# The order of SyncE's transfers in a unit of the attention stage

## The chip, the cores and the metric

The kernel runs on one core of one Trainium2 chip. The metric is the device time of one execution in microseconds, from the core's first to its last instruction and the little that lies around them.

## The reference

`x` is 8 sequences of 1024 tokens with 256 features. Six modulation rows per sequence (`sa, ca, ga, sb, cb, gb`) come from `silu(c) @ wmod`. Cut to what matters:

```
h = layernorm(x) * (1 + ca) + sa
q = h @ W_q ; latent = (h @ W_k + h @ W_v) @ W_down_kv
k = latent @ W_up_k ; v = latent @ W_up_v             # 16 heads of 16
scores = (q . k) / sqrt(256) * exp(-0.01 * |t_q - t_k|)
attn = softmax(scores) @ v
x = x + ga * (attn @ W_o)
h = layernorm(x) * (1 + cb) + sb
x = x + gb * ffn(h)     # silu(gate) * up, inputs and weights rounded in blocks of 16 to 8 levels
```

## The kernel before

The kernel has five stages. `setup_stage` and `project_stage` make the queries, keys and values and store them in DRAM, the queries and keys split into three bf16 parts each (`splits`). `attend_stage` is the one that is changed. `feed_setup_stage` and `feed_stage` do the output projection and the feed-forward part.

`attend_stage` works through 32 units, 8 sequences by 4 groups of 4 heads (`unit = UNITS * b + u`). In a unit, 16 steps (`g` from 0 to 15) go over two halves of 512 queries by 8 blocks of 128 keys. In each step TensorE makes the scores of one key block for 4 heads (L806, L811), ScalarE takes exponentials (L894), and two steps later TensorE multiplies by the values (L839). The decay with distance is built into two versions of the queries and keys, `low` and `up`, whose rows ("stacks": 6 products of bf16 parts, 96 partitions) are loaded for each unit by 12 DMAs of 128 KB each, each of which writes 16 partitions (`load_stack`, L487). Blocks on the diagonal take another way, through ScalarE (L902), GpSimd (L731 times the decay, L738 minus the shift) and ScalarE again (L908).

The softmax needs each row's maximum beforehand. So TensorE also makes the maximum tiles (L782), which VectorE reduces (L947), 8 steps ahead: in the first 8 steps of a unit those of the next unit, in the last 8 those of the unit after that. These read the `low` stacks, of which four buffers exist; `up` stacks and `v` have two. The maxima of a unit are turned and copied out at steps 9 and 10 (L974, L975), go into three more rows of the query stacks (`load_max_rows`, L615) and by way of DRAM into a broadcast to all partitions, the `shift` (L619, L625, 1 MB for each half of the queries).

The sums of the exponentials come out with the product by the values, in row 16 of each head's 32. For each half of the queries ScalarE copies the product out (L887; half 0 at step 9, half 1 at step 1 of the next unit), SyncE sends the sums to DRAM and back so that they lie on 128 partitions (`turn_sums`, L631, L633), VectorE takes reciprocals (`invert`, L981; half 0 at step 15, half 1 at step 10 of the next unit), SyncE sends these to DRAM and broadcasts them (`spread_inverse`, L638, L643), GpSimd multiplies (`normalise`, L744), and SyncE stores the output (`store_out`, L650, four DMAs of 32 KB).

All transfers of the stage are issued by SyncE from one queue in an order that `step` writes out by hand. SyncE waits on semaphores in that order too: for the engines whose data it moves or whose buffers it fills, and, in `turn_sums`, `spread_inverse` and `load_shift`, for its own store to DRAM before it reads the data back. One `step` before the change issues, in this order: after the unit's start (L487's first DMA waits for the exponentials of the unit before), the `low` stacks of the unit two on, the `up` stacks of the next unit, the shift of half 1, the next `v`, the inverse of half 0, the sums of half 1, the output stores, the sums of half 0 (of this unit), the maximum rows of the next unit, its shift of half 0, the inverse of half 1.

VectorE runs its program in order as well, so what stands behind `invert` waits with it:

```
                if g == 10 and unit > 0:
                    invert(unit - 1, 1)
                if g == 15:
                    invert(unit, 0)
```

Of the kernel before, what the change touches and what calls it, by code (L numbers as in the profile page):

```python
# [31 lines left out]
B, S, D = 8, 1024, 256  # L32
# [8 lines left out]
UNITS = H // UH  # L41
# [442 lines left out]
def load_stack(sp, t, dst, terms, b, u, version, loaded):  # L484

    for n, part in enumerate(terms):
        sp.dma_start(dst[n * HD:(n + 1) * HD],  # L487
                     t["splits"][b, version, part, u * UH * HD:(u + 1) * UH * HD, :].rearrange(
                         "(h d) s -> d h s", d=HD)).then_inc(loaded, 16)


def attend_stage(nc, ctx, t, w):
# [4 lines left out]
    STEPS = 16  # L497
# [13 lines left out]
    def sem(name):  # L511
        return st.enter_context(nc.semaphore(name))
# [43 lines left out]
    scores_ready, pv_done = sem("scores_ready"), sem("pv_done")  # L556
# [39 lines left out]
    def _(sp):  # L596
        sp.dma_start(diag_decay[:], t["diag_decay"]).then_inc(const_loaded, 16)

        def load_low(b, u):
            load_stack(sp, t, low[0][u], Q_TERMS, b, u, Q_LOW, low_loaded[u])  # L600
            load_stack(sp, t, low[1][u], K_TERMS, b, u, K_LOW, low_loaded[u])

        def load_up(b, u):
            load_stack(sp, t, up[0][u % 2], Q_TERMS, b, u, Q_UP, up_loaded[u % 2])
            load_stack(sp, t, up[1][u % 2], K_TERMS, b, u, K_UP, up_loaded[u % 2])

        def load_v(b, u):
            sp.dma_start(v[u % 2][:].rearrange("p k h c -> p k (h c)"), t["v"][b, u]).then_inc(v_loaded[u % 2], 16)

        def load_max_rows(unit, u):  # L610
            sp.wait_ge(max_turn_copied, 2 * (unit + 1))
            n = UH * TILES
            for q in (low[0][u], up[0][u % 2]):
                for i in range(3):
                    sp.dma_start(q[KROWS + i:KROWS + i + 1].rearrange("o h (c q) -> o (h c) q", q=P),  # L615
                                 max_turned[i * n:(i + 1) * n, :]).then_inc(max_rows_loaded, 16)
            if unit > 0:
                sp.wait_ge(shift_loaded[1], 16 * unit)
            sp.dma_start(t["max_whole"], max_whole[:]).then_inc(max_stored, 16)  # L619

        def load_shift(unit, hf):
            sp.wait_ge(max_stored, 16 * (unit + 1))
            if unit > 0:
                sp.wait_ge(diag_shifted, 2 * DIAG * (unit - 1) + DIAG * (hf + 1))
            sp.dma_start(shift[:, hf], t["max_whole"].rearrange("(h c) q -> h (c q)", c=TILES)[  # L625
                :, hf * HALF:(hf + 1) * HALF].unsqueeze(0).broadcast_to([P, UH, HALF])).then_inc(shift_loaded[hf], 16)

        def turn_sums(unit, hf):
            n = 2 * unit + hf
            sp.wait_ge(out_copied, n + 1)  # L630
            sp.dma_start(t["sums"][hf], out_t[HD:P:VW, n % OUTS, :]).then_inc(sums_stored[hf], 16)  # L631
            sp.wait_ge(sums_stored[hf], 16 * (unit + 1))
            sp.dma_start(sums[:, hf, :], t["sums"][hf].rearrange("h (a c) -> (h a) c", a=P // UH)  # L633
                         ).then_inc(sums_loaded[hf], 16)

        def spread_inverse(unit, hf):
            sp.wait_ge(inverted[hf], unit + 1)
            sp.dma_start(t["inverse"][hf].rearrange("h (a c) -> (h a) c", a=P // UH), inverse[:, hf, :]  # L638
                         ).then_inc(inverse_stored[hf], 16)
            if unit > 0:  # L640
                sp.wait_ge(out_normal[hf], unit)
            sp.wait_ge(inverse_stored[hf], 16 * (unit + 1))
            sp.dma_start(inverse_rows[:, hf, :], t["inverse"][hf].unsqueeze(1).broadcast_to(  # L643
                [UH, VW, HALF])).then_inc(inverse_loaded[hf], 16)

        def store_out(unit, hf):
            b, u, n = unit // UNITS, unit % UNITS, 2 * unit + hf
            sp.wait_ge(out_normal[hf], unit + 1)
            for h in range(UH):
                sp.dma_start(t["attn_t"][b, u * UH + h, :, hf * HALF:(hf + 1) * HALF],  # L650
                             out_t[h * VW:h * VW + HD, n % OUTS, :]).then_inc(out_stored[n % OUTS], 16)

        def step(b, u, last):
            unit = UNITS * b + u
            if unit > 0:

                sp.wait_ge(exp_done, SCORE_TILES * unit)
                sp.wait_ge(diag_copied, 2 * DIAG * unit)
            if not (last and u >= UNITS - 2):
                load_low(b if u < 2 else b + 1, (u + 2) % UNITS)  # L660
            if not (last and u == UNITS - 1):
                load_up(b if u < UNITS - 1 else b + 1, (u + 1) % UNITS)
            if unit > 0:
                load_shift(unit, 1)
                sp.wait_ge(pv_done, STEPS * unit)
            if not (last and u == UNITS - 1):
                load_v(b if u < UNITS - 1 else b + 1, (u + 1) % UNITS)
            if unit > 0:
                spread_inverse(unit - 1, 0)
                turn_sums(unit - 1, 1)  # L670
                if unit > 1:
                    store_out(unit - 2, 1)
                store_out(unit - 1, 0)
            turn_sums(unit, 0)
            if not (last and u == UNITS - 1):
                load_max_rows(unit + 1, (u + 1) % UNITS)
                load_shift(unit + 1, 0)
            if unit > 0:
                spread_inverse(unit - 1, 1)


        load_up(0, 0)
        load_v(0, 0)
        load_low(0, 1)
        load_max_rows(0, 0)
        load_shift(0, 0)
        load_shift(0, 1)
# [5 lines left out]
        for dst, src in ((w["wdn"][:], t["w_down"].rearrange("(k p) n -> p k n", p=P)),  # L693
# [2 lines left out]
                         (w["wgu"][LAST_I:P, full, :], t["w_up"][0:P - LAST_I, :]),  # L696
                         (w["wgu"][:, full + 1:GC, :], t["w_up"][P - LAST_I:FF, :].rearrange("(k p) n -> p k n", p=P))):
            sp.dma_start(dst, src).then_inc(weights_loaded, 16)
        for u in range(UNITS):
            step(0, u, False)  # L700
        for b in range(1, B - 1):
            for u in range(UNITS):
                step(b, u, False)
        for u in range(UNITS):
            step(B - 1, u, True)
        turn_sums(UNITS * B - 1, 1)
        spread_inverse(UNITS * B - 1, 0)
        spread_inverse(UNITS * B - 1, 1)
# [914 lines left out]
```

## Time and profile before

| | us |
|---|---|
| median of 2 runs | 2910.53 |
| runs | 2895.27, 2925.8 |
| the profiled execution | 2906.44 |
| span of the profiled execution | 2904.6 |

The span is the time from the first to the last instruction; durations below come from that one execution, and times are counted from the start of its span. The attention stage runs from about 350 to 2216 us. Names such as L487 are lines of the kernel before. SPq is SyncE's queue of issued DMAs: its time column is the time that issuing took, not the transfer, and a gap behind an issue is a wait of SyncE. PE is TensorE, DVE VectorE, ACT ScalarE, POOL GpSimd.

### The profile page before, as it was taken

What the parts mean: (1) busy time and instruction counts of PE and PEld (TensorE: products, weight loads), DVE (VectorE), ACT (ScalarE), POOL (GpSimd) and SP (SyncE); (2) the same over time, 40 slices, a digit from 0 to 9 for tenths busy, and PEclk for the clock granted to TensorE, in tenths of its full rate; (3) what the DMA queues carried; (4) which work ended last, traced back from release to release, by engine and by line L of the source; (5) the groups of instructions that cost most, each with busy time, mean ns of one, the idle gap of its engine ahead of it and who ended that gap; (6) DMA issues with size and microseconds to landing.
All of it is one profiled execution on the core that took longest, in us unless ns stands there. A gap on an engine that the chain in (4) does not pass through costs nothing. (4 is left out here: it accounts for less than half of the span.)

```text
span 2904.6 us, 40929 instructions
## 1 busy us (share of the span) xinstructions
PE 2545.5 (88%) x12710; PEld 1048.5 (36%) x12710; DVE 2187.4 (75%) x4371; ACT 1652.9 (57%) x3240; POOL 1328.0 (46%) x1121
## 2 busy tenths in 40 slices
PE   5888689997988989898898888888886799999998
PEld 3333213322322322232232222223212466666665
DVE  5889687876776767677676667667772799999997
ACT  3666427876877777677687767767773122222221
POOL 3566623533533443453353344334442465655654
PEclk8676559998999999899999989999987799999999
DMA  4777965675675577467567656765720111111110
GB/s 151 255 246 246 248 140 92 136 133 101 122 136 109 115 121 129 109 122 139 104 121 122 123 103 117 119 123 113 126 63 21 49 41 44 43 41 42 42 36 17
DMA packets 282952, 323.93 MB, mean 112 GB/s; under 512 B 55664, under 2 KB 183408, under 8 KB 282608
## 3 DMA queue, kind: packets, MB, share of 16 engines
q1 hardware_dynamic: 273520, 312.93, 50.1%
q10 hardware_dynamic: 9216, 8.39, 0.9%
q8 instruction: 102, 1.67, 0.3%
q14 instruction: 114, 0.93, 0.1%
HBM read 234.17 MB, written 85.46 MB: 110 GB/s over the span
## 5 line engine op out<-in xcount | busy, mean ns | idle before, releaser
L947 DVE CUSTOM_DVE_ANT_0 unread<-max_ps,toeplitz_sb 128x1024 bf16<-128x1024 f32 x1024 | 1220.4, 1221 | 295.6 <-PE max_ps L782 291.3
L894 ACT ACTIVATE probs<-score_ps 128x512 f32<-128x512 f32 (+1 forms) x2048 | 1078.9, 586 | 446.5 <-PE score_ps L811 356.7
L782 PE MATMUL max_ps<-k_low,q_low 96*128 96x512 bf16 x2048 | 749.7, 408 | 205.4 <-DVE row_max L947 184.6
L839 PE MATMUL pv_ps<-probs,v 128*32 128x512 f32 x4096 | 569.9, 630 | 0.9 <-ACT probs L908 0.9
L731 POOL TENSOR_TENSOR diag<-diag,diag_decay 128x512 f32<-128x512 f32 x256 | 331.3, 1294 | 314.2 <-ACT diag L902 300.2
L744 POOL TENSOR_TENSOR out_t<-out_t,inverse_rows 128x512 f32<-128x512 f32 x64 | 83.0, 1296 | 763.8 <-DMA inverse_rows<-inverse_dram 761.2
L806 PE MATMUL score_ps<-q_up,k_up 99*128 99x512 bf16 (+3 forms) x1280 | 415.9, 326 | 18.2 <-ACT probs L894 16.6
L811 PE MATMUL score_ps<-q_low,k_low 99*128 99x512 bf16 (+3 forms) x1280 | 425.5, 334 | 5.9 <-ACT probs L894 4.8
L782 PEld LDWEIGHTS max_ps<-k_low,q_low 96*128 96x128 bf16 x2048 | 201.8, 101 | 388.6 <-DVE row_max L947 289.1
L738 POOL TENSOR_TENSOR diag<-diag,shift 128x512 f32<-128x512 f32 x256 | 331.8, 1296 | 21.0 <-DMA shift<-max_whole_dram 1.0
L1346 PE MATMUL gu_ps<-wgu_t,turned 128*128 128x512 f32 (+1 forms) x768 | 316.7, 562 | 0.8 <-DVE hid L1498 0.8
L806 PEld LDWEIGHTS score_ps<-q_up,k_up 99*128 99x128 bf16 x1280 | 124.2, 97 | 485.5 <-ACT probs L894 423.4
L346 POOL TENSOR_TENSOR parts<-rest,parts 128x512 bf16<-128x512 f32 x128 | 172.8, 1369 | 109.1 <-ACT parts L461 107.5
L811 PEld LDWEIGHTS score_ps<-q_low,k_low 99*128 99x128 bf16 x1280 | 128.7, 101 | 251.7 <-ACT probs L894 181.8
L902 ACT ACTIVATE diag<-side_ps 128x512 f32<-128x512 f32 x256 | 161.8, 632 | 73.8 <-PE side_ps L823 73.8
L981 DVE RECIPROCAL inverse<-sums 128x16 f32<-128x16 f32 x64 | 16.0, 250 | 245.5 <-DMA sums<-sums_dram 245.5
L1319 PE MATMUL fdown_ps<-wd_g,hid_t 128*128 128x256 f32 (+1 forms) x768 | 191.4, 391 | 5.1 <-DVE y_out L1512 4.0
L1346 PEld LDWEIGHTS gu_ps<-wgu_t,turned 128*128 128x128 f32 x768 | 142.5, 192 | 142.8 <-issue 124.8
L1378 ACT ACTIVATE silu<-gu_ps 128x704 f32<-128x704 f32 x64 | 48.5, 757 | 251.8 <-PE gu_ps L1346 251.8
L908 ACT ACTIVATE probs<-diag 128x512 f32<-128x512 f32 x256 | 170.0, 664 | 7.7 <-POOL diag L738 7.7
L1319 PEld LDWEIGHTS fdown_ps<-wd_g,hid_t 128*128 128x128 f32 (+1 forms) x768 | 140.3, 191 | 47.1 <-issue 27.3
L1371 ACT ACTIVATE turned<-fturn_ps 128x256 f32<-128x256 f32 x64 | 24.6, 385 | 219.2 <-PE fturn_ps L1336 219.2
(152 smaller groups left out, 2918.9 us busy)
## 6 DMA issues: line engine op xcount, KB each, us to landing
shift<-max_whole_dram SPq DMA_DIRECT2D x64, 1024.0 KB, 6.5
splits<-parts SPq DMA_DIRECT2D x128, 384.0 KB, 2.7
q_low<-splits SPq DMA_DIRECT2D x192, 128.0 KB, 6.0
k_low<-splits SPq DMA_DIRECT2D x192, 128.0 KB, 9.1
q_up<-splits SPq DMA_DIRECT2D x192, 128.0 KB, 10.6
k_up<-splits SPq DMA_DIRECT2D x192, 128.0 KB, 13.5
v_padded<-v_out SPq DMA_DIRECT2D x64, 256.0 KB, 3.7
v<-v_padded SPq DMA_DIRECT2D x32, 512.0 KB, 19.9
```

The source lines that it names most:

```text
L346: nc.gpsimd.tensor_tensor(parts[:, n % RING, 2, :], rest[:, n % RING, :], parts[:, n % RING, 1, :], ALU.subtract).then_inc(low_ready, 1)
L731: nc.gpsimd.tensor_tensor(diag[:, g % 2], diag[:, g % 2], diag_decay[:].unsqueeze(1).broadcast_to([P, UH, P]), ALU.mult).then_inc(diag_dec ...
L738: nc.gpsimd.tensor_tensor(diag[:, g % 2], diag[:, g % 2], shift[:, hf, :, at:at + P], ALU.subtract).then_inc(diag_shifted, 1)
L782: mm = pe.matmul(max_ps[:, i % 2, half * HALF:(half + 1) * HALF], low[0][u][0:KROWS, h, qb * P:(qb + 1) * P], low[1][u][0:KROWS, h, half * ...
L806: mm = pe.matmul(score_ps[:, i % 2, 0:turn - q0], up[1][u % 2][:, h, ks], up[0][u % 2][:, h, q0:turn], start=True, stop=True)
L811: mm = pe.matmul(score_ps[:, i % 2, turn - q0:HALF], low[1][u][:, h, ks], low[0][u][:, h, turn:q1], start=True, stop=True)
L839: mm = pe.matmul(pv_ps[h * VW:(h + 1) * VW, :], v[u % 2][:, kb, h, :], probs[:, g % PROBS, h, :], start=(kb == 0), stop=(kb == TILES - 1))
L894: nc.scalar.activation(probs[:, g % PROBS, h, first:end], score_ps[:, i % 2, first:end], ACT.Exp).then_inc(exp_done, 1)
L908: nc.scalar.activation(probs[:, g % PROBS, :, at:at + P], diag[:, g % 2], ACT.Exp).then_inc(diag_exp_done, 1)
L947: nc.vector.tensor_tensor_reduce(unread[:, i % 2, :], max_ps[:, i % 2, :], toeplitz[:, at:at + S], 1.0, -3.0e38, ALU.mult, ALU.max, row_ma ...
L1319: mm = pe.matmul(down_ps[:, 0:D], hid_t[i % 2][0:rows, c, :], w["wd_g"][0:rows, b, c, :], start=(c == 0), stop=(c == IC - 1))
L1346: mm = pe.matmul(gu_ps[:, c:min(c + HALF, GU)], turned[i % 2][:, k, :], w["wgu_t"][:, k, c:min(c + HALF, GU)], start=(k == 0), stop=(k == ...
```

## The change

Only SyncE's program in `attend_stage` is changed, and in it the order in which `step` issues its transfers. The inverse of half 0, the shift of half 1 and the sums of half 1 come first, then the next unit's `up` stacks and `v`, then the output stores, the sums of half 0, the maximum rows, the shift of half 0 and the inverse of half 1 as before; the `low` stacks come last, and those of the unit three on, not two. `low` of unit 2 is now loaded ahead of the loop. The three loops over `step` become one; all other engines' programs are as before.

```diff
-        def step(b, u, last):
-            unit = UNITS * b + u
+        def step(unit):
+            nonlast = unit < UNITS * B - 1
             if unit > 0:
                 sp.wait_ge(exp_done, SCORE_TILES * unit)
                 sp.wait_ge(diag_copied, 2 * DIAG * unit)
-            if not (last and u >= UNITS - 2):
-                load_low(b if u < 2 else b + 1, (u + 2) % UNITS)
-            if not (last and u == UNITS - 1):
-                load_up(b if u < UNITS - 1 else b + 1, (u + 1) % UNITS)
+                spread_inverse(unit - 1, 0)
+                load_shift(unit, 1)
+                turn_sums(unit - 1, 1)
+            if nonlast:
+                load_up((unit + 1) // UNITS, (unit + 1) % UNITS)
+                if unit > 0:
+                    sp.wait_ge(pv_done, STEPS * unit)
+                load_v((unit + 1) // UNITS, (unit + 1) % UNITS)
+            if unit > 1:
+                store_out(unit - 2, 1)
             if unit > 0:
-                load_shift(unit, 1)
-                sp.wait_ge(pv_done, STEPS * unit)
-            if not (last and u == UNITS - 1):
-                load_v(b if u < UNITS - 1 else b + 1, (u + 1) % UNITS)
-            if unit > 0:
-                spread_inverse(unit - 1, 0)
-                turn_sums(unit - 1, 1)
-                if unit > 1:
-                    store_out(unit - 2, 1)
                 store_out(unit - 1, 0)
             turn_sums(unit, 0)
-            if not (last and u == UNITS - 1):
-                load_max_rows(unit + 1, (u + 1) % UNITS)
+            if nonlast:
+                load_max_rows(unit + 1, (unit + 1) % UNITS)
                 load_shift(unit + 1, 0)
             if unit > 0:
                 spread_inverse(unit - 1, 1)
+            if unit + 3 < UNITS * B:
+                load_low((unit + 3) // UNITS, (unit + 3) % UNITS)
...
         load_low(0, 1)
+        load_low(0, 2)
         load_max_rows(0, 0)
```

SyncE at the start of a unit in the middle of the loop, before. `q_low`, `k_low`, `q_up` and `k_up` are stacks, `inverse_dram` and `sums_dram` the small tables in DRAM, `shift` the broadcast maximum, `attn_t` the output:

```order
L487 DMA q_low<-splits 16x4x1024 x6
L487 DMA k_low<-splits 16x4x1024 x6
L487 DMA q_up<-splits 16x4x1024 x6
L487 DMA k_up<-splits 16x4x1024 x6
L625 DMA shift<-max_whole_dram 128x4x512
L608 DMA v<-v_padded 128x1024
L638 DMA inverse_dram<-inverse 128x16
L643 DMA inverse_rows<-inverse_dram 128x1x512
L631 DMA sums_dram<-out_t 4x512
L633 DMA sums<-sums_dram 128x16
L650 DMA attn_t<-out_t 16x512 x8
```

The same place now:

```order
L638 DMA inverse_dram<-inverse 128x16
L643 DMA inverse_rows<-inverse_dram 128x1x512
L625 DMA shift<-max_whole_dram 128x4x512
L631 DMA sums_dram<-out_t 4x512
L633 DMA sums<-sums_dram 128x16
L487 DMA q_up<-splits 16x4x1024 x6
L487 DMA k_up<-splits 16x4x1024 x6
L608 DMA v<-v_padded 128x1024
L650 DMA attn_t<-out_t 16x512 x8
```

The inverse, the shift and the sums stand ahead of the next unit's stacks, and the output stores stand right behind `v`.

SyncE at the end of a unit and the start of the next one, before:

```order
L625 DMA shift<-max_whole_dram 128x4x512
L638 DMA inverse_dram<-inverse 128x16
L643 DMA inverse_rows<-inverse_dram 128x1x512
L487 DMA q_low<-splits 16x4x1024 x6
L487 DMA k_low<-splits 16x4x1024 x6
L487 DMA q_up<-splits 16x4x1024 x6
```

And now:

```order
L625 DMA shift<-max_whole_dram 128x4x512
L638 DMA inverse_dram<-inverse 128x16
L643 DMA inverse_rows<-inverse_dram 128x1x512
L487 DMA q_low<-splits 16x4x1024 x6
L487 DMA k_low<-splits 16x4x1024 x6
L638 DMA inverse_dram<-inverse 128x16
```

The `low` stacks follow the same inverse broadcast as before, but behind them comes the next unit's inverse store and no second set of stacks.

## Rows read from the trace of the kernel before

**Rows 1.** Waits, 560 to 2095 us: who waited for whom; total us, times, longest.

```profile
ACT probs L894 <- PE score_ps L811: 333.6, 276, 10.7
...
DVE inverse L981 <- DMA sums<-sums_dram: 204.4, 27, 11.5
...
POOL diag L738 <- DMA shift<-max_whole_dram: 1.0, 2, 0.8
```

**Rows 2.** SyncE's own waits, 517 to 2091 us.

```profile
SPq L642 <- DMA inverse_dram<-inverse: 603.3, 56, 19.7
...
SPq L608 <- PE pv_ps L839: 34.0, 21, 5.5
SPq L625 <- DMA max_whole_dram<-max_whole: 33.8, 28, 2.7
SPq L487 <- ACT probs L894: 7.1, 20, 0.6
```

**Rows 3.** Timeline of SyncE in one unit: start, us of issuing, what.

```profile
1238.23 3.88 SPq L487 DMA_DIRECT2D q_low<-splits  x6
...
1272.40 0.59 SPq L643 DMA_DIRECT2D inverse_rows<-inverse_dram  x1
...
1277.74 0.32 SPq L633 DMA_DIRECT2D sums<-sums_dram  x1
...
1283.52 0.34 SPq L633 DMA_DIRECT2D sums<-sums_dram  x1
...
1290.14 0.39 SPq L625 DMA_DIRECT2D shift<-max_whole_dram  x1
1290.57 0.50 SPq L638 DMA_DIRECT2D inverse_dram<-inverse  x1
1295.76 0.58 SPq L643 DMA_DIRECT2D inverse_rows<-inverse_dram  x1
1296.44 2.76 SPq L487 DMA_DIRECT2D q_low<-splits  x6
```

**Rows 4.** Timeline of SyncE: starts of the first, one middle and the last circle.

```profile
455.22 0.38 SPq L625 DMA_DIRECT2D shift<-max_whole_dram  x1
464.03 2.68 SPq L487 DMA_DIRECT2D q_low<-splits  x6
...
1187.89 2.76 SPq L487 DMA_DIRECT2D q_low<-splits  x6
...
1215.13 0.58 SPq L643 DMA_DIRECT2D inverse_rows<-inverse_dram  x1
...
2090.90 2.76 SPq L487 DMA_DIRECT2D q_up<-splits  x6
```

**Rows 5.** Timeline of SyncE at the stage's end, where its queue is quiet.

```profile
2200.99 0.43 SPq L638 DMA_DIRECT2D inverse_dram<-inverse  x1
2202.56 0.56 SPq L643 DMA_DIRECT2D inverse_rows<-inverse_dram  x1
2203.16 0.48 SPq L638 DMA_DIRECT2D inverse_dram<-inverse  x1
2207.60 0.56 SPq L643 DMA_DIRECT2D inverse_rows<-inverse_dram  x1
```

**Rows 6.** Stretches while stacks load: busy by engine, clock, DMA share, GB/s last.

```profile
466.00:478.00 12.00, 11.71 (x83) 4.21 (x82) 9.61 (x17) 11.25 (x24) 9.05 (x8) 1.00 1.09 135
1190.00:1206.00 16.00, 15.71 (x99) 4.67 (x98) 12.95 (x23) 14.25 (x29) 7.88 (x7) 1.00 1.06 196
1240.00:1252.00 12.00, 11.71 (x83) 4.20 (x83) 9.61 (x17) 11.26 (x24) 10.29 (x9) 1.00 1.04 140
```

**Rows 7.** Timeline of VectorE: reciprocals at steps 15, 10 and 15, unit 2.

```profile
518.58 0.25 DVE L981 RECIPROCAL inverse<-sums 128x16 f32<-128x16 f32 x1
...
551.65 0.25 DVE L981 RECIPROCAL inverse<-sums 128x16 f32<-128x16 f32 x1
...
565.96 0.25 DVE L981 RECIPROCAL inverse<-sums 128x16 f32<-128x16 f32 x1
```

More of the change, by code:

```diff
@@ L698, in _ @@
             sp.dma_start(dst, src).then_inc(weights_loaded, 16)
[L699 to L705, printed above, removed]
+        for unit in range(UNITS * B):
+            step(unit)
         turn_sums(UNITS * B - 1, 1)
```

## The prediction

> **What bounds the kernel now.** I read the waits of the engines first, then SyncE's own waits, then SyncE's timeline of one unit. In the attention stage the reader is to see one chain of waits [rows 1]: VectorE stands 27 times, 204.4 us in all, ahead of the reciprocal of the sums (L981); behind that instruction its maxima (L947) stand, so TensorE gets no free bank for its maximum tiles, and ScalarE's exponentials wait for scores for 333.6 us, up to 10.7 us at once. It looks as if VectorE's wait were the bound. But SyncE's waits [rows 2] say whose clock runs: over 28 units it waited 603.3 us for its own inverse stores and 33.8 us for the store of the maxima, and only 34.0 us for TensorE and 7.1 us for ScalarE. SyncE issues everything in one order and stops at each store whose result it reads back, and what it stops for is its own queue. Its timeline [rows 3] shows the circle of one unit, 1238.23 to 1296.44. The stacks go out first; an inverse store of 8 KB, issued behind them, lets SyncE go on only at 1272.40; then the sums of half one make their trip, the output stores go out, the sums of half zero, the maximum rows, the broadcast maximum, the second inverse. From 464.03 to 2090.90 there are 29 such circles [rows 4], 1626.9 us, 56.1 us each (50.3 us in the one from 1187.89 to 1238.23). The engines alone need less: the one unit in which no wait for sums is shown took 565.96 - 518.58 = 47.4 us [rows 7]. So SyncE with its queue is the bound, and VectorE's wait is only where the engines notice it.
>
> **The change part by part.** No transfer is removed or added; VectorE, ScalarE, TensorE and GpSimd keep their instructions. So the new time follows from SyncE's circle, added up anew. Its pieces first.
>
> An inverse store takes 1.57 us on a quiet queue (2200.99 to 2202.56) and 4.44 us right behind an inverse broadcast (2203.16 to 2207.60) [rows 5]; so the broadcast of 256 KB holds the queue for 2.9 us. Behind a broadcast maximum the store takes 5.19 us (1290.57 to 1295.76) [rows 3], 3.6 us over the quiet trip, and the maximum was issued 0.43 us ahead: 4.0 us. From the inverse broadcast (1272.40) to the next stacks (1296.44) are 24.0 us here and 23.1 us in the unit before (1215.13 to 1238.23) [rows 3, 4]; I take their mean, 23.6. That leaves 56.1 - 23.6 = 32.5 us as the mean from the first stack to the inverse broadcast (34.2 us in this unit). Off it come 3.3 us for the inverse broadcast ahead of the stacks and the start, 4.0 us for the broadcast maximum, 0.8 us for landing: 24.4 us for 24 stack DMAs of 128 KB and V of 512 KB, 3.67 MB, or 150 GB/s. At that rate twelve stack DMAs hold the queue for 10.5 us and V for 3.5 us. The rate is not steady: 140 GB/s in one unit, 196 in another, 135 in the first, which started from a quiet queue [rows 6]. This spread is the largest unknown.
>
> The new circle, from the first stack of unit three on:
> - stacks of unit three on, with the inverse store of half zero behind them: 3.3 + 10.5 + 0.8 = 14.6 us;
> - inverse broadcast, broadcast maximum, sums of half one out: 5.3 us today without the maximum (1272.40 to 1277.74), and 4.0 us for it: 9.3 us;
> - sums back, then the next unit's stacks, V and the eight output stores, and the sums of half zero behind all of them: 0.4 + 0.9 to start, 10.5 + 3.5 + 1.7 (256 KB of output at the same 150 GB/s) + 0.8 = 17.8 us. SyncE's issues here are 21 at 0.46 us (2.76 us for six in the row of 2090.90 [rows 4]), 9.7 us, and lie inside the data; the output stores wait for GpSimd's products (L744), whose inverse rows go out ahead of the stacks;
> - sums back, maximum rows, maximum out and broadcast, inverse of half one: as today, 1283.52 to 1296.44: 12.9 us.
>
> Sum 54.6 us against 56.1. What is saved is the output stores' issue, which now runs while data moves, less their own data and one more start of the queue. Five stops for a round trip remain, as before, and SyncE still makes them one after the other.
>
> What becomes of the waits. The sums of half one are there 14.6 + 9.3 + 2 = 25.9 us after the first stack, and VectorE wants them 33 us into its unit (518.58 to 551.65) [rows 7]: the wait of 204.4 us goes. It does not become time, since the circle is still 7 us longer than the engines' 47.4. What is late next is the end of the circle: the maximum rows land some 48 us after the first stack, the broadcast maximum of the next unit some 53 us. TensorE's first scores of a unit then wait for the rows, or GpSimd's subtraction (L738), which today waits for its maximum 1.0 us in all [rows 1], waits for the maximum. I cost this at nothing beside the circle, because it is the circle.
>
> The first stack of the loop now goes out at the end of step 0, right behind the broadcast maximum of 455.22, at about 455.6 instead of 464.03 [rows 4]: 8.4 us once. In the last two units no stacks of unit three on are left; there the engines set the pace as they do now, and I move nothing. The extra stack load ahead of the loop (12 DMAs) lies beside the 32 first maximum tiles; without that cover it would cost 10.5 us once. The loop's end in place of 2090.90 is 455.6 + 29 x 54.6 = 2039.0, so 51.9 us earlier. The profiled execution took 2906.4 us (span 2904.6, and 1.8 around it; the median of the runs shown is 2910.5, 4 us above): 2906.4 - 51.9 = 2854.5, say 2855 us.
>
> Bounds of the unknown rate, over all 3.67 MB: at 135 GB/s it takes 27.2 us, the circle 57.4, the loop ends at 2120.2: 29 us slower, 2936 us. At 196 it takes 18.7 us, the circle 48.9, the loop ends at 1873.7: 217 us faster, 2689 us. I take 150, the mean over 29 circles, because the stacks of unit three on keep the same transfers ahead of them.
>
> The rows show slow stacks (135 to 196 GB/s with the DMA engines busy throughout [rows 6]) beside a broadcast maximum that moves 1 MB in 4.0 us, about 260 GB/s. The Trainium skill (SBUF — State Buffer, section "Door 1: The DMA port swizzle") says that bandwidth depends on how many of the 16 ports the partitions reach, four neighbouring partitions sharing one. A stack DMA writes 16 partitions: 4 ports, a quarter of the page's 435 GB/s, an estimated 109. By that rate 3.67 MB would take 33.7 us, the circle 63.9 and the kernel 3124 us. The slowest row stands at 135, above it, so the rule alone is not the price.
>
> **The rivals.**
> - The named wait is the bound. Then units run at 47.4 us, and 29 x 8.7 = 252 us and the 8 us of the start go: about 2646 us. For it: the large wait itself and the unit of 47.4 us. Against it: SyncE waits for no engine to speak of, and its circle would have to shrink by 9 us though all its stops remain. 6 in 100.
> - Shorter drains run faster. With the stacks in two lots the mean rate could rise to 175 GB/s: 21.0 us, circle 51.2, loop end 2040 - 29 x 3.4, about 1940, some 151 us faster: 2756 us. For it: 196 GB/s happens with the same transfers. Against it: the second lot starts behind nothing but the 8 KB of sums. 24 in 100.
> - Slower: each lot starts from a quiet queue and runs like the first unit's. At 135 GB/s that is 2936 us. It decides as soon as the mean rate is under 140 GB/s (circle 56.4: 56.1 and the 0.3 us a circle that the early start pays), and is slower by 2% under 130 GB/s (circle 58.4). For it: the 135 GB/s row is the one that started from quiet; the change adds such a start to each unit, that of the next unit's stacks. Against it: the first lot still follows an inverse broadcast. 16 in 100, of which 9 beyond 2%.
>
> **How the numbers follow.** The forecast (circle 53.5 to 56.3 us) has the remaining 54 in 100. About 2% (58 us) is what a measurement of this kernel can tell from no change; that is a circle of 54.4, inside the forecast's own span, so I give 14 of its 54 to faster and 40 to within. Faster: 6 + 24 + 14 = 44; within: 40 + 7 = 47; slower: 9. The forecast's own range is 2823 to 2904 us. The range for 8 in 10 leaves out the first rival, the fastest drains and the slower end: 2710 to 2932 us.
>
> **What would show each step.** Right: VectorE's wait at L981 nearly gone in the units; waits of ScalarE and TensorE of some 7 us a unit still there, now at a unit's start; GpSimd waiting at L738 for the broadcast maximum; SyncE's circle 54 to 56 us with waits for its own stores and hardly any for engines. Wrong: a circle of 48 us with SyncE waiting for ScalarE's exponentials at L487 or its successor (then the engines bound it); rates of the stacks outside 140 to 160 GB/s in the windows of the two lots; a wait of SyncE for copies of the output ahead of the sums (L631), which I take as none.

## The result and the profile after

The changed kernel takes 2853.6 us (median of 11 runs, 2838.3 to 2877.8) against 2908.7 us of the kernel before (10 runs, 2895.3 to 2925.8): a ratio of 0.980 with an interval of 0.977 to 0.984. The forecast was 2855 us. The profiled execution took 2857.0 us with a span of 2855.2, against 2906.4 before: 49.4 us less. In the attention stage's code, lines of the engines other than SyncE now stand 5 lower (L947 is L942, L738 is L733, L981 is L976); SyncE's helpers keep their lines.

The waits of the engines after, 560 to 2050 us, as in [rows 1]:

```profile
DVE unread L942 <- PE max_ps L777: 397.2, 431, 5.4
...
ACT probs L889 <- PE score_ps L806: 246.9, 313, 6.7
POOL diag L733 <- DMA shift<-max_whole_dram: 210.8, 28, 10.8
...
PE score_ps L806 <- DMA q_up<-max_turned: 88.2, 24, 6.4
...
DVE inverse L976 <- DMA sums<-sums_dram: 7.9, 7, 1.9
```

VectorE's wait for the sums fell from 204.4 to 7.9 us. In its place GpSimd waits 28 times for the broadcast maximum (1.0 us in all before) and TensorE 24 times for the maximum rows, 88.2 us. ScalarE still stands for scores up to 6.7 us at once. The wait has moved from the middle of a unit to its start, where the end of SyncE's circle meets the next unit.

SyncE's own waits after, 500 to 2040 us, as in [rows 2]:

```profile
SPq L642 <- DMA inverse_dram<-inverse: 424.3, 55, 13.2
SPq L633 <- DMA sums_dram<-out_t: 355.7, 56, 8.4
SPq L625 <- DMA max_whole_dram<-max_whole: 29.4, 29, 1.7
...
SPq L638 <- ACT probs L889: 1.7, 3, 1.1
SPq L608 <- PE pv_ps L834: 1.5, 5, 0.5
```

SyncE waits 809 us for its own stores and about 4 us for engines; its wait for TensorE (34.0 us before) is gone too. It is more clearly the bound than before. Part of its waiting has moved from the inverse stores to the sums, for which it waited less before (517 to 2091 us, as in [rows 2]):

```profile
SPq L633 <- DMA sums_dram<-out_t: 145.3, 56, 4.3
```

SyncE's timeline after: the start of the first circle, one whole circle, the start of the last lot of `low` stacks, and the last inverse store of the stage, which answers to 2203.16 in [rows 5]:

```profile
456.46 3.27 SPq L487 DMA_DIRECT2D q_low<-splits  x6
...
1224.04 2.88 SPq L487 DMA_DIRECT2D q_low<-splits  x6
...
1241.07 0.59 SPq L643 DMA_DIRECT2D inverse_rows<-inverse_dram  x1
1241.76 0.43 SPq L625 DMA_DIRECT2D shift<-max_whole_dram  x1
1242.23 0.54 SPq L631 DMA_DIRECT2D sums_dram<-out_t  x1
1250.00 0.33 SPq L633 DMA_DIRECT2D sums<-sums_dram  x1
...
1256.47 3.67 SPq L650 DMA_DIRECT2D attn_t<-out_t  x8
...
1266.65 0.33 SPq L633 DMA_DIRECT2D sums<-sums_dram  x1
...
1278.80 2.81 SPq L487 DMA_DIRECT2D q_low<-splits  x6
...
1989.88 2.82 SPq L487 DMA_DIRECT2D q_low<-splits  x6
...
2153.22 0.48 SPq L638 DMA_DIRECT2D inverse_dram<-inverse  x1
```

From 456.46 to 1989.88 there are 28 circles of 54.8 us in the mean (52.0 to 57.5); 54.6 were predicted, and 56.1 measured before [rows 4]. The next circle ends at 2045.71, 45.2 us ahead of 2090.90 [rows 4]. The last row stood at 2203.16 before [rows 5], so 49.9 us were gained by the stage's end: the last two units took 107.5 us in place of 112.3. The rest of the program kept the gain. The four pieces, as means from the trace (the circle at 1224.04 has 17.0, 8.9, 16.7 and 12.2 us):

| piece, up to | predicted us | measured us (lowest to highest) |
|---|---|---|
| inverse broadcast of half 0 (L643) | 14.6 | 16.9 (13.1 to 19.4) |
| sums of half 1 back (L633) | 9.3 | 9.0 |
| sums of half 0 back (L633) | 17.8 | 16.5 |
| the next stacks (L487) | 12.9 | 12.4 |

The first piece is 2.3 us longer than in the sum, and the others are 2.1 us under it. The stretches of the two lots (a lot is a set of stack DMAs issued together, here twelve) in the circle at 1224.04 show where; the columns are as in [rows 6], DMA share and GB/s last:

```profile
1226.50:1236.50 10.00, 10.00 (x57) 3.37 (x55) 7.22 (x12) 8.66 (x19) 7.04 (x6) 0.85 1.07 143
1236.50:1240.00 3.50, 3.50 (x20) 0.89 (x18) 2.54 (x5) 2.72 (x6) 0.00 (x0) 1.00 0.30 59
1250.50:1262.50 12.00, 12.00 (x83) 4.33 (x84) 9.97 (x20) 10.07 (x21) 5.12 (x4) 1.00 1.01 142
1262.50:1265.00 2.50, 2.50 (x28) 1.32 (x24) 2.02 (x5) 2.50 (x7) 1.75 (x2) 1.00 0.84 277
```

While stacks load, all DMA engines are busy and move 142 or 143 GB/s. The low lot ends in a tail of 3.5 us with a DMA share of 0.30 at 59 GB/s, and the inverse store behind it lets SyncE go on only at 1241.07. In the up lot V and the output stores stand behind the stacks; they run at 277 GB/s, and there is hardly a tail. Over the 28 low lots behind the first one the time from the last half microsecond with a DMA share of 0.8 to the broadcast is 4.5 us (3.6 to 5.4; 2.3 in the first lot); in 27 up lots the same time to the read of the sums is 1.8 us (1.3 to 2.6).

The reciprocals of VectorE in the same unit and the next, as in [rows 7] (steps 10, 15, 10 and 15):

```profile
1254.42 0.23 DVE L976 RECIPROCAL inverse<-sums 128x16 f32<-128x16 f32 x1
1268.78 0.25 DVE L976 RECIPROCAL inverse<-sums 128x16 f32<-128x16 f32 x1
1308.88 0.23 DVE L976 RECIPROCAL inverse<-sums 128x16 f32<-128x16 f32 x1
1323.24 0.25 DVE L976 RECIPROCAL inverse<-sums 128x16 f32<-128x16 f32 x1
```

From step 10 to 15 VectorE needs 14.36 us, nearly as in [rows 7] (14.31). From step 15 to step 10 it takes 40.1 us instead of 33.1: the 7.0 us over the engines' pace lie there, at the start of the unit.

### The profile page after: what moved, and what is told of

The parts are those of the page before. It is cut to its first block and busy times, and to the rows that moved or that the text cites. A ratio compares the mean times of both kernels' runs of the same rounds, so it can differ in the third digit from the quotient of the medians.

```text
span 2855.2 us, 40928 instructions
## 1 busy us (share of the span) xinstructions
PE 2542.8 (89%) x12710; PEld 1051.0 (37%) x12710; DVE 2201.2 (77%) x4371; ACT 1657.4 (58%) x3240; POOL 1331.5 (47%) x1121
## 5 line engine op out<-in xcount | busy, mean ns | idle before, releaser
L942 DVE CUSTOM_DVE_ANT_0 unread<-max_ps,toeplitz_sb 128x1024 bf16<-128x1024 f32 x1024 | 1221.3, 1222 | 435.2 <-PE max_ps L777 430.2
L806 PE MATMUL score_ps<-q_low,k_low 99*128 99x512 bf16 (+3 forms) x1280 | 426.2, 335 | 99.9 <-DMA q_up<-max_turned 88.2
L733 POOL TENSOR_TENSOR diag<-diag,shift 128x512 f32<-128x512 f32 x256 | 333.6, 1303 | 228.6 <-DMA shift<-max_whole_dram 210.8
L834 PEld LDWEIGHTS pv_ps<-probs,v 128*32 128x32 f32 x4096 | 82.1, 110 | 136.2 <-issue 129.0
```

Of the source, the lines that this page charges most:

```text
L733: nc.gpsimd.tensor_tensor(diag[:, g % 2], diag[:, g % 2], shift[:, hf, :, at:at + P], ALU.subtract).then_inc(diag_shifted, 1)
L806: mm = pe.matmul(score_ps[:, i % 2, turn - q0:HALF], low[1][u][:, h, ks], low[0][u][:, h, turn:q1], start=True, stop=True)
L834: mm = pe.matmul(pv_ps[h * VW:(h + 1) * VW, :], v[u % 2][:, kb, h, :], probs[:, g % PROBS, h, :], start=(kb == 0), stop=(kb == TILES - 1))
L942: nc.vector.tensor_tensor_reduce(unread[:, i % 2, :], max_ps[:, i % 2, :], toeplitz[:, at:at + S], 1.0, -3.0e38, ALU.mult, ALU.max, row_ma ...
```

## The experiments

The theory: SyncE's serial circle (bulk drains and round trips, one after the other) sets the unit's length, and the change shortened it by the issue of the output stores less what these move. The first rival: VectorE's named wait was the bound. The second: the order itself, with the small transfers first, was the gain, whoever issues the output stores.

The kernels were run on two chips, e1, e4, e5 and e6 on one and the rest on the other; each ratio is to the kernel before on the same chip. "Unit" is the time from the first to the last store of the maxima (L619 or its successor) in the profile, over its 31 spacings; by it the kernel before has 55.78 us (398.6 to 2127.7) and the changed one 54.24 (397.7 to 2079.1), both from the execution of the section above. A unit comes from one profiled execution, a median from all runs.

| kernel | median us | ratio (interval) | unit us |
|---|---|---|---|
| e1_late_invert | 2934.4 | 1.002 (0.998 to 1.006) | 57.14 |
| e4_after_short_up | 2653.2 | 0.905 (0.899 to 0.910) | 47.66 |
| e5_low_two_ahead | 2840.7 | 0.968 (0.961 to 0.975) | 53.69 |
| e6_interleaved | 2652.5 | 0.905 (0.899 to 0.910) | 47.81 |
| e2_before_pool_stores | 2790.8 | 0.955 (0.949 to 0.962) | 52.47 |
| e3_after_pool_stores | 2819.4 | 0.964 (0.958 to 0.970) | 52.89 |
| e7_after_again | 2863.8 | 0.980 (0.972 to 0.988) | 54.40 |
| e8_low_two_ahead_again | 2854.5 | 0.976 (0.970 to 0.982) | 54.33 |

### The named wait alone: e1_late_invert

The kernel before, with the reciprocal of half 1 four steps later, where its sums are there:

```diff
-                if g == 10 and unit > 0:
+                if g == 14 and unit > 0:
                     invert(unit - 1, 1)
```

> The kernel before, with one edit: VectorE's reciprocal of the sums of half one stands at step 14 instead of step 10, where the sums have long landed, so its wait goes; SyncE's order stays as before. Theory (SyncE's circle is the bound): the 204 us of waits at the reciprocal go, the circle stays at 55.5 to 56.5 us and the time within 1% of the kernel before (2885 to 2930 us); the engines then wait elsewhere, for the maximum rows or the broadcast maximum. Rival (VectorE's wait is the bound): about 7 us a unit over 29 units go, some 2705 us.

The time is that of the kernel before, within 0.7%. The unit of 57.14 us lies above the 55.5 to 56.5 that were expected, but its profiled execution was the longest of ten (2946.7 us). The waits of the engines and of SyncE in it, 560 to 1850 us, in two views:

```profile
POOL out_t L744 <- DMA inverse_rows<-inverse_dram: 644.2, 33, 31.2
...
DVE unread L947 <- PE max_ps L782: 416.4, 392, 9.5
ACT probs L908 <- POOL diag L738: 175.8, 43, 8.5
...
POOL diag L738 <- DMA shift<-max_whole_dram: 59.7, 23, 4.2
```

```profile
SPq L642 <- DMA inverse_dram<-inverse: 502.1, 45, 20.7
SPq L633 <- DMA sums_dram<-out_t: 114.5, 45, 4.4
SPq L608 <- PE pv_ps L839: 39.0, 18, 3.9
```

No wait of VectorE for the sums stands there any more. ScalarE now stands for 175.8 us behind GpSimd's diagonal blocks. SyncE waits for its inverse store as before. The 204.4 us were a place, not a cost; the first rival falls.

### A shorter circle: e4_after_short_up

The changed kernel; from unit 2 on, the `up` stacks get one product of six (two DMAs in place of twelve), and TensorE's wait for them counts the fewer DMAs:

```diff
-                load_up((unit + 1) // UNITS, (unit + 1) % UNITS)
...
+                    load_stack(sp, t, up[0][u % 2], Q_TERMS[:1], b, u, Q_UP, up_loaded[u % 2])
+                    load_stack(sp, t, up[1][u % 2], K_TERMS[:1], b, u, K_UP, up_loaded[u % 2])
```

> The kernel after, with less to load: from unit 2 on, only the first of the six products of the up stacks is loaded, 2 DMAs instead of 12 (the other five keep the rows of units 0 and 1, so the scores of the upper part are only roughly those of the reference). Nothing that an engine does changes. Theory (SyncE's circle is the bound): the circle loses 10 x 128 KB at 150 GB/s, 8.7 us, and would be 46 us, below the engines' 47.4; so the engines bind, units of 47.4 to 48.5 us, 29 x 6.3 to 7.4 us less: 2640 to 2670 us, and SyncE begins to wait for ScalarE's exponentials. Rival (with VectorE's wait gone the engines are the bound already): no change, 2854 us within 1%.

The time fell into the range that was expected. The unit is 47.66 us, the engines' pace of 47.4 [rows 7]. SyncE's waits for engines and the busy times of the stretch 560 to 1850 us:

```profile
SPq L631 <- ACT out_t L887: 31.0, 21, 3.9
...
SPq L638 <- ACT probs L894: 1.9, 4, 1.0
```

```profile
560.00:1850.00 1290.00, 1281.55 (x8332) 433.87 (x8329) 1067.39 (x1957) 1109.55 (x2233) 628.77 (x493) 1.00 0.55 114
```

TensorE is busy for 1281.55 of 1290 us: the engines bound it here. Of where SyncE would notice that, the expectation was wrong: it waits for ScalarE's copy of the output ahead of the sums (L631), not for the exponentials (1.9 us). With transfers shortened and no instruction of an engine touched, the ratio falls from 0.980 to 0.905; so the transfers of the circle bound the changed kernel.

### Where the low stacks stand: e5_low_two_ahead and its repeat

The changed kernel, with the `low` stacks of the unit two on right ahead of the `up` stacks, so that there is one lot again, now behind the small transfers:

```diff
+            if unit + 2 < UNITS * B:
+                load_low((unit + 2) // UNITS, (unit + 2) % UNITS)
             if nonlast:
                 load_up((unit + 1) // UNITS, (unit + 1) % UNITS)
...
-            if unit + 3 < UNITS * B:
-                load_low((unit + 3) // UNITS, (unit + 3) % UNITS)
```

> The kernel after, with the low stacks loaded as before the change: two units ahead, right ahead of the up stacks; the inverse, the shift and the sums still come first. Theory (the circle is a sum of drains and stops, whatever their order): inverse store behind its own broadcast 4.4 us, then 9.3, then one drain of both stacks, V and stores 28.3, then 12.9: 54.9 us, against 54.8 after; plus the 8 us of the early first stack: 2850 to 2890 us. Rival (the earlier load of the low stacks is what paid): the time of the kernel before, 2895 to 2925 us. Rival (the order of the sums alone pays, the stacks at the end cost): below 2840 us.

> The order with the low stacks two units ahead and ahead of the up stacks, beside the kernel after on one chip. Its circle was 54.0 us in its first profile and 54.8 in the kernel after. Theory (the low stacks' place at the end of the circle brings nothing, and one drain of both saves a stop): 0.5 to 1.5% below the kernel after. Rival (the difference was one between chips): equal to the kernel after within 0.4%.

It ran at 0.968, under the 2850 us expected at the least, and at 0.976 when repeated, beside 0.980 (0.972 to 0.988) for the changed kernel on that chip; the three intervals overlap. The repeat is 0.3% below the changed kernel, inside the 0.4% of its rival and short of the 0.5% of its theory. A gain of the one lot over the two is not shown, and neither is one of loading `low` three units ahead. The waits of e5_low_two_ahead, 560 to 1850 us, SyncE's and then the engines':

```profile
SPq L633 <- DMA sums_dram<-out_t: 252.7, 47, 8.0
SPq L642 <- DMA inverse_dram<-inverse: 196.0, 48, 5.5
SPq L631 <- ACT out_t L881: 170.9, 40, 7.9
```

```profile
PEld max_ps L776 <- DMA k_low<-splits: 108.8, 24, 7.6
PE max_ps L776 <- DMA k_low<-splits: 101.7, 24, 7.3
```

SyncE's waits for its own stores shrink by more than it gains: it reaches the sums early and waits for ScalarE, while TensorE waits 24 times for the low stacks, up to 7.3 us. So two units ahead is too late for low stacks that stand behind the small transfers; that three units ahead is what lets them stand last follows from this, but was not run by itself.

### Output stores off SyncE: e2_before_pool_stores and e3_after_pool_stores

The same edit in the kernel before and in the changed one: GpSimd issues the output stores behind its product.

```diff
-                store_out(unit - 1, 0)
...
             if unit > 0:
                 normalise(unit - 1, 0)
+                store_out(unit - 1, 0)
```

> The kernel before, with the output stores issued by GpSimd right behind its products, not by SyncE. Theory (SyncE's circle is the bound, and the 3.7 us in which it issued the eight stores with nothing else moving are what the change saved most of): the circle goes from 56.1 to some 52.5 us and the time by 29 x 3.6 = 104 us, a ratio of 0.955 to 0.975 to the kernel before. Rival (the stores' issue is hidden beside other work): ratio 0.99 to 1.01. Unknown: what GpSimd's issuing takes in GpSimd's own time; it has some 20 us of idle a unit.

> The kernel after, with the output stores issued by GpSimd. Theory: in the order after, SyncE issues the stores while stacks move, so only their data (1.7 us a unit) can leave the circle: 53 to 54.8 us, 0 to 50 us less than the kernel after, a ratio of 0.963 to 0.981 to the kernel before. Rival (the stores cost the order after their full issue as well): 104 us less than the kernel after, a ratio of about 0.945.

GpSimd's timeline in e2_before_pool_stores, one set of four stores:

```profile
1236.32 1.25 POOL L731 TENSOR_TENSOR out_t<-out_t,inverse_rows 128x512 f32<-128x512 f32 x1 [19.88 <-DMA inverse_rows<-inverse_dram]
1237.86 1.98 POOL L738 DMA_DIRECT2D attn_t<-out_t  x4 [0.29 <-POOL out_t L731]
```

The edit takes 3.3 us a unit off the kernel before (55.78 to 52.47) and 1.35 off the changed one (54.24 to 52.89); by the medians on one chip, 134 and 44 us. Both ratios lie in the ranges that were expected. Without these stores in SyncE's queue, the new order is 0.42 us a unit longer than the old one, and the kernel 1.0% slower (2819.4 to 2790.8). So the order alone gains nothing; the second rival falls. With the stores in the queue the new order gains 61 us on that chip (2925.2 to 2863.8), without them it loses 29. The difference of some 90 us, 3.1 us for each of 29 circles, is what hiding the stores' issue was worth (3.67 us for eight, 1256.47 in the timeline after, now beside stacks in flight).

### Same transfers, no idle round trip: e6_interleaved

The changed kernel's transfers, each store to DRAM separated from the read of its result, with a lot of stack DMAs between the two:

```diff
-                spread_inverse(unit - 1, 0)
+                store_inverse(unit - 1, 0)
+            up_part(unit + 1, 0)
+            if unit > 0:
+                read_inverse(unit - 1, 0)
                 load_shift(unit, 1)
-                turn_sums(unit - 1, 1)
+                store_sums(unit - 1, 1)
+            up_part(unit + 1, 1)
+            if unit > 0:
+                read_sums(unit - 1, 1)
...
+            low_part(unit + 3, 0, 0, TERMS)
...
-            turn_sums(unit, 0)
+            store_sums(unit, 0)
+            low_part(unit + 3, 1, 0, 3)
+            read_sums(unit, 0)
...
+            if unit > 0:
+                store_inverse(unit - 1, 1)
+            low_part(unit + 3, 1, 3, TERMS)
+            if nonlast:
                 load_shift(unit + 1, 0)
             if unit > 0:
-                spread_inverse(unit - 1, 1)
...
+                read_inverse(unit - 1, 1)
```

> The kernel after, with the same transfers in a finer order: the stacks in lots of 3 or 6 DMAs, one lot behind each small store that SyncE has to wait for (inverse, sums of half one, sums of half zero, maximum), so that data move during its stops. Theory (the circle is the bound and its stops are 15 to 20 us of it): the circle falls below the engines' 47.4 us, units of 47.4 to 49 us, 2640 to 2690 us, and SyncE waits for ScalarE's exponentials at a unit's start. Rival (the engines bind since the change): no change, 2854 us within 1%. Rival (the rate of the stacks falls when they are broken up, so that the queue's data alone fill the circle): 2750 to 2850 us.

2652.5 us: 272 us under the kernel before on that chip (2924.9), with every byte still moved, and the unit at the engines' pace. SyncE's waits and the busy times of 560 to 1850 us:

```profile
SPq L672 <- DMA sums_dram<-out_t: 284.2, 40, 11.1
SPq L654 <- DVE inverse L1024: 186.9, 27, 8.3
SPq L668 <- ACT out_t L930: 99.0, 52, 4.8
SPq L661 <- DMA inverse_dram<-inverse: 11.2, 4, 6.7
```

```profile
560.00:1850.00 1290.00, 1278.58 (x8298) 431.85 (x8298) 1063.96 (x1952) 1105.53 (x2225) 624.29 (x490) 1.00 0.74 140
```

SyncE's wait for its inverse stores nearly goes: it issues stacks meanwhile, and now stands 27 times for VectorE's reciprocal, so the engines lead. The expectation put that wait at the exponentials; it lies at the reciprocal and at the copy. The wait for the sums' stores stays, 284.2 us, but TensorE is busy for 1278.58 of 1290 us beside it. The DMA share rises from 0.65 in the changed kernel to 0.74. The changed kernel leaves its queue idle in the round trips, and that, not the amount of data, is what it pays above the engines' pace.

### The changed kernel again: e7_after_again

> The changed kernel itself, on the chip of the other three, as their measure: a ratio of 0.977 to 0.984 to the kernel before.

It repeats the result, 0.980, on another chip.

## Why the prediction was right, and where it was off

- **What bounds the kernel.** Right, and shown: taking the named wait away moved nothing (e1), shortening SyncE's circle brought the engines' pace (e4), and so did filling its idle round trips (e6).
- **The circle.** 54.8 us for 54.6 predicted, and it is right as a sum, not in each term. The term that was mis-sized is the first, "stacks of unit three on, with the inverse store of half zero behind them: 3.3 + 10.5 + 0.8 = 14.6 us"; it measured 16.9. The rate held nearly while all DMA engines were busy (146 GB/s in the mean), but the lot does not keep it to its end: in the tail at 59 GB/s some 0.2 MB take 3.5 us, where 146 GB/s would give 1.4. That is an estimated 2.1 of the 2.3 us.
- **The third piece.** 17.8 predicted, 16.5 measured. One rate of 150 GB/s was taken for stacks, V and output alike. In the rows after, what stands behind the stacks runs at 277 GB/s and the stacks at 142. The 0.8 us for landing, which was read from no row, was too short here: 1.8 us pass from the end of full activity to the read. The mistakes in the first and the third piece come from one mean over unlike transfers. That mean was taken from a circle that moves the same bytes, so their sum could come out; that it did so within 0.2 us is luck.
- **The waits.** As named: L981's wait went and was not time; GpSimd's wait at its subtraction and TensorE's for the maximum rows took its place.
- **The rate.** The stacks' mean over the 8 us from the second microsecond of each lot is 146 GB/s (125 to 198) in the low lots and 144 (132 to 158) in the up lots; in the kernel before the same time of 29 lots has 150 (129 to 194). The means lie in the band of 140 to 160 that was set as a mark; single lots do not. Neither the faster nor the slower rival came: splitting the lot left the mean rate nearly where it was. The 135 GB/s of the first lot [rows 6] was no sign of what a start from a quiet queue costs: the first lot after has 189.
- **The start and the end.** The first stack went out at 456.46 (455.6 predicted). The loop's end came at 2045.71 and not at 2039.0, by the later start and 0.2 us a circle. The last two units, for which the prediction moved nothing, gave 4.7 us of that back, so that 49.4 us stand in the profiled execution where 51.9 were predicted. The two misses nearly cancel, which is luck as well.
- **No wait for the copy of the output (L631).** Right for the changed kernel. It is the next one in line: it shows as soon as the circle gets shorter (e4, e6) or the sums are asked for earlier (e5).
- **What stays open.** The tail holds a DMA share near a quarter, which would fit 4 of 16 engines left with work; which ones, and why, was not tested, nor why one lot has a tail and another none.

## What to carry to other kernels

The wait that an engine's list names is where a lateness is noticed; look for the issuer that waits only for its own transfers, add up its circle, and test that by moving the waiting instruction alone. In an in-order queue put bulk transfers between a small store and the read of its result, so that the round trip is not waited out with the queue idle: on top of the new order that brought the kernel to 0.905 of its time before (272 us), where the reordering that kept all its stops brought it to 0.980 (55 us). When estimating, give the tail of a lot and each kind of transfer its own rate, not one mean.

## What was not expected of the hardware

Lots of stack DMAs of 16 partitions each do not end alike. From the end of full DMA activity to SyncE's next step it is 4.5 us where only a store of 8 KB stands behind the twelve, and 1.8 us where V and the output stand there; the 24 stacks of e5_low_two_ahead, with V and the output behind them, have 1.8 us too. But bulk behind a lot is not the whole reason: in the kernel before, the broadcast maximum and V, 1.5 MB, stand behind 24 stacks, and it is 3.4 us (2.5 to 4.3, 29 lots). In the unit of [rows 3] that lot ends so:

```profile
1267.50:1269.00 1.50, 1.50 (x11) 0.59 (x7) 0.83 (x2) 1.16 (x3) 0.00 (x0) 1.00 1.08 411
1269.00:1272.00 3.00, 3.00 (x17) 0.84 (x17) 2.69 (x6) 2.22 (x5) 0.00 (x0) 1.00 0.27 89
```

The granted clock followed the waits, too: in the changed kernel TensorE was busy for 1.84 of the 5 us from 1269 us on, where a unit starts late, and was then granted 0.50 of its clock, the 1.2 GHz level, in the 2 us behind them, though busy throughout; in e6_interleaved, where TensorE hardly stands idle, the whole stretch of units has 1.00 (2.4 GHz). The two stretches of the changed kernel:

```profile
1269.00:1274.00 5.00, 1.84 (x5) 0.73 (x6) 0.07 (x2) 1.07 (x3) 1.18 (x1) 0.64 0.09 16
1274.00:1276.00 2.00, 2.00 (x12) 0.92 (x14) 1.63 (x3) 1.15 (x3) 0.00 (x0) 0.50 0.92 350
```
